# A gated graph layer on one core: the state rows and the results travel in two halves, on two DMA queues

## The chip, the cores and the metric

The kernel runs on one core of a Trainium2 chip. The metric is the device time of one execution in microseconds (us). Before the change it is 899.93 us, the median of three runs (899.42 to 900.1).

## What is computed

`x` is 8192 x 128, `adj` is 8192 x 8192, all float32. The reference, cut to its core:

```python
agg = adj @ x
msg = relu(agg @ W_msg.T + b_msg)
gi  = msg @ W_ih.T + b_ih          # three blocks of 128: r, z, n
gh  = x @ W_hh.T + b_hh            # three blocks of 128: r, z, n
r, z = sigmoid(i_r + h_r), sigmoid(i_z + h_z)
n   = tanh(i_n + r * h_n)
out = layernorm(x + (1 - z) * n + z * x)
```

Nearly all of the work is `adj @ x`: 268 MB of `adj` are read once, and each 32-bit product is made of several TensorE passes over a high and a low part of the operands.

## The kernel before, in words

**Tiles and pieces.** The 8192 rows are done in 16 tiles of 512. In a tile, `adj` comes in four chunks of 4 MB (`q` = 0 to 3) into `raw`, which has two slots; a chunk holds four pieces, so a tile has 16 pieces (`s` = 0 to 15). A slot is free for its next chunk when VectorE has turned the four pieces in it.

**Who does what in a piece.** DVE turns the piece with 32 x 32 blocks into `turned`, a ring of four (L348). ACT rounds it into `high` (L545), one of two buffers. POOL subtracts to get `low` (L699); one 512-column block in some pieces is left to DVE (L356), after ACT has copied `high` into PSUM (L555). PE multiplies: `turned` with the whole `x` (L776), then `high` with `x_low` and `x_high` (L781, L782), and one piece later `low` with `x_high` (L793). Tiles accumulate in `ps_even` and `ps_odd` by turns. `x` is kept in SBUF as high and low parts from the start.

**The gated unit and the norm of a tile** are spread as extra instructions over the pieces of the next tile (`gru(u, s)`). ACT copies `agg` from PSUM at s = 3 (L641), and PE's matmul with `W_msg` waits for it (L833). The norm comes last: DVE's statistics at s = 14, POOL's `rstd` and `shift`, and at s = 15 four ACT instructions that write the result `y` (L605, one per quarter `h` of the rows). On ACT the next instruction is then piece 0 of the following tile: its L545, for which PE waits at L781.

**The two queues.** SP issues nothing but DMAs. ACT issues DMAs too, between its compute instructions, from the same instruction stream. Each 4 MB chunk goes as four transfers of 1 MB, two on SP's queue (L257, partitions 0 to 63) and two on ACT's (L523, partitions 64 to 127). Both are issued when the slot has been turned: on SP by a wait of its own, on ACT in `next_chunk`, which stands ahead of the rounding of pieces 3, 7, 11 and 15. DVE starts on a chunk when both queues' parts have landed (`raw_in`).

**The rows of x and the result.** The gated unit needs the tile's own 512 rows of `x`, 256 KB, with partition p holding rows 4p to 4p + 3 (`rows[p, h, :]`, 2 KB that lie together in HBM). SP loads them in `load_rows(t)` (L265 to L269), behind chunk 0 of tile t, once PE has turned those of the tile before (`state_turned`). PE needs them at s = 10 of tile t (L806). SP stores the result of tile u in `store(u)` (L271 to L273): it waits for the four L605 (`normed`), and then issues one transfer of 256 KB, again 2 KB per partition. The wait for its landing (`stored`) is DVE's, at s = 9 of the next use of that buffer (L386), and again in the last tile (L426). The last tile's result has four transfers of its own, `store_quads`, and is not touched by the change.

```python
def load_rows(t):                                   # SP, L265
    if not isinstance(t, int) or t:
        sp.wait_ge(state_turned, t)
    sp.dma_start(rows[:, :, :], rows_v[t]).then_inc(rows_in, 16)

def store(u):                                       # SP, L271
    sp.wait_ge(normed, QUADS * (u + 1))
    sp.dma_start(out_v[u], y).then_inc(stored, 16)
```

Of the kernel before, what the change touches and what calls it, by code (L numbers as in the profile page):

```python
# [5 lines left out]
def gated_graph_layer(nc, x, adj, w_msg, b_msg, w_ih, w_hh, b_ih, b_hh, out):  # L6
# [28 lines left out]
    QUADS = P // LANES  # L35
# [74 lines left out]
    with ctx:  # L110
# [125 lines left out]
        def _(sp):  # L236
# [28 lines left out]
            def load_rows(t):  # L265

                if not isinstance(t, int) or t:
                    sp.wait_ge(state_turned, t)
                sp.dma_start(rows[:, :, :], rows_v[t]).then_inc(rows_in, 16)  # L269

            def store(u):  # L271
                sp.wait_ge(normed, QUADS * (u + 1))
                sp.dma_start(out_v[u], y).then_inc(stored, 16)  # L273
# [35 lines left out]
            sp.wait_ge(stored, 16 * (TILES - 1 + QUADS))  # L309
# [3 lines left out]
        def _(ve):  # L313
# [63 lines left out]
            def gru(u, s):  # L377
# [5 lines left out]
                if s == 9:  # L383
                    ve.wait_ge(r_done, u + 1)
                    if not isinstance(u, int) or u:
                        ve.wait_ge(stored, 16 * u)  # L386
                    nc.vector.scalar_tensor_tensor(mixed, ps_r[:, :], 1.0, half_hn,
                                                   ALU.add, ALU.mult).then_inc(gated, 1)
# [26 lines left out]
            def last_gru():  # L415
# [10 lines left out]
                ve.wait_ge(stored, 16 * LAST)  # L426
# [75 lines left out]
        def _(act):  # L502
# [22 lines left out]

            def next_chunk(t, s, last):

                q, k = divmod(s, PIECES_CHUNK)
                if k == PIECES_CHUNK - 1:
                    act.wait_ge(piece_turned, PIECES * t + s + 1)  # L530
                    if q + RAW < CHUNKS:
                        load_chunk(t, q + RAW)
                    elif not last:
                        load_chunk(t + 1, q + RAW - CHUNKS)
# [40 lines left out]
            def gru(u, s, odd):  # L575
# [25 lines left out]
                if s == 15:  # L601

                    act.wait_ge(shift_done, u + 1)
                    for h in range(QUADS):
                        nc.scalar.activation(y[:, h, :], ps_m[:, h * D:(h + 1) * D], ACT.Identity,  # L605
                                             bias=shift[:, h:h + 1], scale=rstd[:, h:h + 1]).then_inc(normed, 1)

# [52 lines left out]
            load_chunk(0, 1)  # L660
            for s in range(PIECES):
# [3 lines left out]
                early(0, s)  # L665
                if s == PIECES - 1:
                    act.wait_ge(bias_done, 3)
            with act.Fori(1, TILES - 2, 2) as pair:
                for odd in (1, 0):
                    t = pair + 1 - odd  # L670
                    for s in range(PIECES):
# [4 lines left out]
                        early(t, s)  # L676
            for s in range(PIECES):
# [78 lines left out]
        def _(pe):  # L756
# [47 lines left out]
            def early(t, s):  # L804
                if s == 10:
                    pe.wait_ge(rows_in, 16 * (t + 1))  # L806
# [125 lines left out]
```

## Time and profile before

| | |
|---|---|
| median of three runs | 899.93 us |
| the profiled execution's own time | 899.06 us |
| its span, first to last instruction | 897.3 us |
| outside the span | 1.8 us |
| PE, DVE, ACT, POOL busy | 860.6, 785.2, 617.1, 785.5 us |
| mean rate of the DMAs over the span | 314 GB/s |
| granted TensorE clock, mean | 0.992 of full speed |

The busy times say which engine has least room; PE's are modelled ends of pipelined matmuls, so they tell where PE waits, and not how well it is used. ACT's and SP's queues appear as ACTq and SPq: those rows are the sequencer issuing, and are not counted as busy time of the engine. Where a time of a DMA "to landing" is given, it runs from its issue to the last of its semaphore increments.

### The profile page before, as it was taken

What the parts mean: (1) busy time and instruction counts of PE and PEld (TensorE: products, weight loads), DVE (VectorE), ACT (ScalarE), POOL (GpSimd) and SP (SyncE); (2) the same over time, 40 slices, a digit from 0 to 9 for tenths busy, and PEclk for the clock granted to TensorE, in tenths of its full rate; (3) what the DMA queues carried; (4) which work ended last, traced back from release to release, by engine and by line L of the source; (5) the groups of instructions that cost most, each with busy time, mean ns of one, the idle gap of its engine ahead of it and who ended that gap; (6) DMA issues with size and microseconds to landing.
All of it is one profiled execution on the core that took longest, in us unless ns stands there. A gap on an engine that the chain in (4) does not pass through costs nothing.

```text
span 897.3 us, 12427 instructions
## 1 busy us (share of the span) xinstructions
PE 860.6 (96%) x3372; PEld 624.8 (70%) x3372; DVE 785.2 (88%) x738; ACT 617.1 (69%) x647; POOL 785.5 (88%) x330
## 2 busy tenths in 40 slices
PE   3889998999999999999999999999999999999995
PEld 1457676777777777777777777777777777777774
DVE  3688898898989899898989989898898989899793
ACT  1356766677776777767677777767777676777773
POOL 3579898799998989999898999989899998989992
PEclk9899999999999999999999999999999999999998
DMA  9999999899999999999999999999999999999930
GB/s 253 355 339 330 297 340 326 281 334 329 321 355 332 328 308 342 332 312 360 329 329 311 342 337 323 344 330 330 305 334 333 315 366 320 340 311 340 325 95 24
DMA packets 151741, 281.68 MB, mean 314 GB/s; under 512 B 5031, under 2 KB 18734, under 8 KB 151726
## 3 DMA queue, kind: packets, MB, share of 16 engines
q1 hardware_dynamic: 78454, 144.98, 49.4%
q10 hardware_dynamic: 73272, 136.52, 45.3%
q8 instruction: 7, 0.11, 0.1%
q14 instruction: 8, 0.07, 0.0%
HBM read 277.29 MB, written 4.19 MB: 314 GB/s over the span
## 4 chain that ended last, share of the span: by engine, by line
PE 86%; DMA 4%; DVE 3%; ACTq 2%; POOL 1%; ACT 1%; issue 1%; POOLq 0%; DVEq 0%
PE ps_odd L781 10%; PE ps_odd L793 10%; PE ps_odd L782 10%; PE ps_even L781 10%; PE ps_even L782 10%; PE ps_even L793 10%; PE ps_odd L776 8%; PE ps_even L776 8%; DMA raw<-in_adj 4%; DVE turned L348 2%; PE ps_m L833 2%; POOL low L699 1%; ACT high L545 1%; ACTq L505 1%; PE ps_z L800 1%
## 5 line engine op out<-in xcount | busy, mean ns | idle before, releaser
L699 POOL TENSOR_TENSOR low<-turned,high 128x1024 fp32r<-128x1024 f32 (+1 forms) x256 | 754.2, 2966 | 80.4 <-PE ps_odd L793 28.8
L348 DVE STREAM_TRANSPOSE turned<-raw 128x2048 f32<-128x2048 f32 x256 | 581.7, 2292 | 76.1 <-DMA raw<-in_adj 73.6
L545 ACT ACTIVATE high<-turned 128x1536 fp32r<-128x1536 f32 (+1 forms) x256 | 408.5, 1596 | 193.5 <-POOL low L699 111.7
L781 PE MATMUL ps_even<-high,x_low 128*128 128x512 f32 x384 | 193.3, 503 | 2.2 <-ACT high L545 2.2
L781 PE MATMUL ps_odd<-high,x_low 128*128 128x512 f32 x384 | 193.6, 504 | 0.1
L782 PE MATMUL ps_even<-high,x_high 128*128 128x512 f32 x384 | 152.4, 397 | 0.0
L555 ACT ACTIVATE ps_high<-high 128x512 f32<-128x512 f32 x192 | 116.0, 604 | 51.1 <-DVE low L356 40.8
L782 PE MATMUL ps_odd<-high,x_high 128*128 128x512 f32 x384 | 151.0, 393 | 0.0
L356 DVE TENSOR_TENSOR low<-turned,ps_high 128x512 fp32r<-128x512 f32 x192 | 125.2, 652 | 5.4 <-PE ps_even L793 3.7
L793 PE MATMUL ps_odd<-low,x_high 128*128 128x512 f32 x384 | 109.2, 392 | 1.2 <-POOL low L699 1.2
L793 PE MATMUL ps_even<-low,x_high 128*128 128x512 f32 x384 | 109.1, 392 | 0.0
L776 PE MATMUL ps_even<-turned,x_whole 128*128 128x512 f32 x192 | 100.0, 602 | 6.6 <-DVE turned L348 6.6
L781 PEld LDWEIGHTS ps_even<-high,x_low 128*128 128x128 f32 x384 | 72.9, 190 | 44.7 <-issue 22.4
L781 PEld LDWEIGHTS ps_odd<-high,x_low 128*128 128x128 f32 x384 | 72.1, 188 | 38.2 <-issue 24.3
L776 PE MATMUL ps_odd<-turned,x_whole 128*128 128x512 f32 x192 | 98.0, 591 | 0.0
L782 PEld LDWEIGHTS ps_odd<-high,x_high 128*128 128x128 f32 x384 | 72.3, 188 | 36.4 <-issue 24.7
L782 PEld LDWEIGHTS ps_even<-high,x_high 128*128 128x128 f32 x384 | 73.0, 190 | 35.0 <-issue 22.8
L793 PEld LDWEIGHTS ps_odd<-low,x_high 128*128 128x128 f32 x384 | 72.0, 188 | 17.8 <-POOL low L699 1.7
L793 PEld LDWEIGHTS ps_even<-low,x_high 128*128 128x128 f32 x384 | 72.4, 189 | 16.3
L776 PEld LDWEIGHTS ps_even<-turned,x_whole 128*128 128x128 f32 x192 | 35.9, 192 | 15.6 <-issue 8.1
L776 PEld LDWEIGHTS ps_odd<-turned,x_whole 128*128 128x128 f32 x192 | 35.6, 189 | 7.5
L605 ACT ACTIVATE work<-ps_m,shift,rstd 128x128 f32<-128x128 f32 x60 | 22.4, 453 | 0.0
(145 smaller groups left out, 600.0 us busy)
## 6 DMA issues: line engine op xcount, KB each, us to landing
raw<-in_adj SPq DMA_DIRECT2D x126, 1024.0 KB, 12.3
raw<-in_adj ACTq DMA_DIRECT2D x126, 1024.0 KB, 13.4
rows<-in_x SPq DMA_DIRECT2D x16, 256.0 KB, 10.0
out<-work SPq DMA_DIRECT2D x15, 256.0 KB, 9.3
raw<-in_x ACTq DMA_DIRECT2D x8, 256.0 KB, 10.3
raw<-in_x SPq DMA_DIRECT2D x8, 256.0 KB, 9.1
raw<-in_adj SPq DMA_DIRECT2D x4, 512.0 KB, 13.0
raw<-in_adj ACTq DMA_DIRECT2D x4, 512.0 KB, 13.8
```

What stands on the lines that cost most here:

```text
L348: nc.vector.transpose(dst, src).then_inc(piece_turned, 1)
L356: nc.vector.tensor_tensor(lows_of[s % HALVES][:, b * ROWS:(b + 1) * ROWS], turned[:, s % RING, b, :], ps_high[:, :], ALU.subtract).then_in ...
L505: act.dma_start(x_stage[LANES * h:LANES * (h + 1), x_blocks(q), :], x_v[h, :, x_blocks(q), :]).then_inc(x_in[q], 16)
L545: nc.scalar.activation(highs[s % HALVES][:, 0:n * ROWS], turned[:, s % RING, 0:n, :].rearrange("p b r -> p (b r)"), ACT.Copy).then_inc(hig ...
L555: nc.scalar.activation(ps_high[:, :], highs[s % HALVES][:, b * ROWS:(b + 1) * ROWS].bitcast(fp32), ACT.Copy).then_inc(high_copied, 1)
L605: nc.scalar.activation(y[:, h, :], ps_m[:, h * D:(h + 1) * D], ACT.Identity, bias=shift[:, h:h + 1], scale=rstd[:, h:h + 1]).then_inc(norm ...
L699: nc.gpsimd.tensor_tensor(lows_of[s % HALVES][:, 0:n], turned[:, s % RING, :, :].rearrange("p b r -> p (b r)")[:, 0:n], highs[s % HALVES][ ...
L776: nc.tensor.matmul(ps[:, :], x_whole[:, s // PER, s % PER, :], turned[:, s % RING, SPLIT, :], start=start, stop=False)
L781: nc.tensor.matmul(ps[:, :], x_block(x_low, x_low_last, s, b), rhs, start=False, stop=False)
L782: last = nc.tensor.matmul(ps[:, :], x_block(x_high, x_high_last, s, b), rhs, start=False, stop=False)
L793: last = nc.tensor.matmul(ps[:, :], x_block(x_high, x_high_last, s, b), lows_of[s % HALVES][:, b * ROWS:(b + 1) * ROWS], start=False, stop ...
L833: nc.tensor.matmul(ps_m[:, :], w_msg_t[:, :], agg, start=True, stop=True).then_inc(msg_mm, 1)
```

## The change: halves on two queues

The rows of `x` (`h` = 0, 1) and the first half of the result stay on SP's queue. The other half (`h` = 2, 3) of both goes on ACT's. Per partition each half is 1 KB in place of 2 KB. On ACT, `load_rows(0)` comes behind the first chunk loads, and `load_rows(t + 1)` at the end of piece 14 of tile t; ACT has waited for `state_turned` at piece 13 already, so there is no new wait there. `store(u)` on ACT stands right behind the four L605, at the end of piece 15, with a wait for all four of them. All counts of `rows_in` and `stored` double.

```diff
@@ SP @@
-                sp.dma_start(rows[:, :, :], rows_v[t]).then_inc(rows_in, 16)
+                sp.dma_start(rows[:, 0:HALVES, :], rows_v[t, :, 0:HALVES, :]).then_inc(rows_in, 16)
             def store(u):
                 sp.wait_ge(normed, QUADS * (u + 1))
-                sp.dma_start(out_v[u], y).then_inc(stored, 16)
+                sp.dma_start(out_v[u, :, 0:HALVES, :], y[:, 0:HALVES, :]).then_inc(stored, 16)
...
-            sp.wait_ge(stored, 16 * (TILES - 1 + QUADS))
+            sp.wait_ge(stored, 16 * (HALVES * LAST + QUADS))
@@ VectorE, gru s == 9 and last_gru @@
-                        ve.wait_ge(stored, 16 * u)
+                        ve.wait_ge(stored, 16 * HALVES * u)
...
-                ve.wait_ge(stored, 16 * LAST)
+                ve.wait_ge(stored, 16 * HALVES * LAST)
@@ ScalarE @@
+            def load_rows(t):
+                act.dma_start(rows[:, HALVES:QUADS, :], rows_v[t, :, HALVES:QUADS, :]).then_inc(rows_in, 16)
+
+            def store(u):
+                act.wait_ge(normed, QUADS * (u + 1))
+                act.dma_start(out_v[u, :, HALVES:QUADS, :], y[:, HALVES:QUADS, :]).then_inc(stored, 16)
...
                     for h in range(QUADS):
                         nc.scalar.activation(y[:, h, :], ps_m[:, h * D:(h + 1) * D], ACT.Identity,
                                              bias=shift[:, h:h + 1], scale=rstd[:, h:h + 1]).then_inc(normed, 1)
+                    store(u)
...
             load_chunk(0, 1)
+            load_rows(0)
...
                 early(0, s)
+                if s == PIECES - 2:
+                    load_rows(1)
...
                         early(t, s)
+                        if s == PIECES - 2:
+                            load_rows(t + 1)
@@ TensorE @@
-                    pe.wait_ge(rows_in, 16 * (t + 1))
+                    pe.wait_ge(rows_in, 16 * HALVES * (t + 1))
```

## Rows read from the trace of the kernel before

**Rows 1.** The page: the chain that ended last, by engine.
```profile
PE 86%; DMA 4%; DVE 3%; ACTq 2%; POOL 1%; ACT 1%; issue 1%; POOLq 0%; DVEq 0%
```

**Rows 2.** Windows of 50 us: busy us per engine, then TensorE clock, DMA share, GB/s.
```profile
130.00:180.00 50.00, 47.46 (x178) 33.98 (x177) 43.11 (x42) 34.31 (x37) 41.71 (x19) 0.97 0.93 309
480.00:530.00 50.00, 50.00 (x200) 36.68 (x199) 47.13 (x44) 37.32 (x40) 46.87 (x20) 1.00 1.01 342
```

**Rows 3.** Waits of PE from 34 to 180 us: total us, times, longest.
```profile
PE ps_m L833 <- ACT work L641: 3.7, 2, 2.4
```

**Rows 4.** Timeline of PE, those two waits: start, us, what, idle before.
```profile
98.68 1.12 PE L833 MATMUL ps_m<-work,w_msg_t 128*128 128x512 f32 x2 [1.28 <-ACT work L641]
...
154.04 1.12 PE L833 MATMUL ps_m<-work,w_msg_t 128*128 128x512 f32 x2 [2.41 <-ACT work L641]
```

**Rows 5.** Timeline of ACT and its queue, from piece 14 to the next tile's piece 0.
```profile
398.11 1.48 ACT L545 ACTIVATE high<-turned 128x1536 fp32r<-128x1536 f32 x1
400.40 0.94 ACTq L523 DMA_DIRECT2D raw<-in_adj  x2
401.54 1.92 ACT L545 ACTIVATE high<-turned 128x2048 fp32r<-128x2048 f32 x1 [1.95 <-issue]
...
404.03 1.50 ACT L605 ACTIVATE work<-ps_m,shift,rstd 128x128 f32<-128x128 f32 x4
405.42 1.49 ACT L545 ACTIVATE high<-turned 128x1536 fp32r<-128x1536 f32 x1
```

**Rows 6.** Timeline of SP's queue at the same boundary.
```profile
405.70 0.37 SPq L273 DMA_DIRECT2D out<-work  x1
```

**Rows 7.** Timeline of PE: its first matmul with that piece 0.
```profile
407.88 0.80 PE L781 MATMUL ps_odd<-high,x_low 128*128 128x512 f32 x1
```

**Rows 8.** Timelines of ACT and PE: piece 0 at two later boundaries.
```profile
667.26 1.50 ACT L545 ACTIVATE high<-turned 128x1536 fp32r<-128x1536 f32 x1
...
669.32 0.80 PE L781 MATMUL ps_even<-high,x_low 128*128 128x512 f32 x1
...
719.77 1.50 ACT L545 ACTIVATE high<-turned 128x1536 fp32r<-128x1536 f32 x1
...
721.67 0.80 PE L781 MATMUL ps_odd<-high,x_low 128*128 128x512 f32 x1
```

**Rows 9.** Timeline of ACT and its queue: a DMA is issued under a running instruction.
```profile
79.46 1.48 ACT L545 ACTIVATE high<-turned 128x1536 fp32r<-128x1536 f32 x1
80.60 0.92 ACTq L523 DMA_DIRECT2D raw<-in_adj  x2
```

**Rows 10.** Timelines of ACT and the queues: the longest issues, and ACT's first piece.
```profile
26.79 2.28 SPq L269 DMA_DIRECT2D rows<-in_x  x1
...
29.44 1.49 ACT L545 ACTIVATE high<-turned 128x1536 fp32r<-128x1536 f32 x1 [7.43 <-DVE turned L348]
...
148.64 2.00 ACTq L523 DMA_DIRECT2D raw<-in_adj  x2
```

**Rows 11.** The page's DMA issues, ACT's chunks: count, KB each, median us to landing.
```profile
raw<-in_adj ACTq DMA_DIRECT2D x126, 1024.0 KB, 13.4
```

**Rows 12.** Timeline of DVE: it waits for chunks 0 and 1 of a tile.
```profile
402.00 4.50 DVE L348 STREAM_TRANSPOSE turned<-raw 128x2048 f32<-128x2048 f32 x2 [0.59 <-DMA raw<-in_adj]
...
415.11 2.31 DVE L348 STREAM_TRANSPOSE turned<-raw 128x2048 f32<-128x2048 f32 x1 [2.45 <-DMA raw<-in_adj]
```

**Rows 13.** Windows, columns as in rows 2: 1 KB packets, a gap, 2 KB packets.
```profile
24.00:29.00 5.00, 2.36 (x6) 0.76 (x4) 4.80 (x8) 0.00 (x0) 0.00 (x0) 0.99 1.10 348
...
410.00:411.00 1.00, 1.00 (x6) 0.83 (x5) 1.00 (x1) 0.89 (x2) 1.00 (x1) 1.00 1.05 381
401.00:402.00 1.00, 1.00 (x5) 0.66 (x4) 0.41 (x1) 0.46 (x1) 0.92 (x3) 1.00 0.50 59
```

**Rows 14.** Timelines of ACT and PE: the first piece of chunk 1.
```profile
418.13 1.50 ACT L545 ACTIVATE high<-turned 128x1536 fp32r<-128x1536 f32 x1 [0.65 <-POOL low L699]
...
421.00 0.80 PE L781 MATMUL ps_odd<-high,x_low 128*128 128x512 f32 x1
```

## The prediction, made before the change was timed

> **What bounds the kernel now.** I read the chain that ended last first: it is 86% PE and 4% DMA [rows 1]. Next the windows of 50 us. From 180 to 872 us PE has no idle time in any of them, as in the window from 480 us, while the one from 130 us shows 2.54 us without PE [rows 2]. The DMA engines are nearly as full, with a share of 0.93 and 1.01 [rows 2], so the queues must be read closely too. Third come PE's waits: between 34 and 180 us the largest total is 3.7 us in two waits for ACT's copy of `agg` [rows 3], 1.28 us at 98.68 and 2.41 us at 154.04 [rows 4]; from 180 to 872 us the view lists none. So a delay counts from 180 us on only where it is longer than the time by which its product is early at PE. A gain counts only ahead of 154 us, and at most the 3.69 us of those two waits.
>
> **Step 1, half of the store on ACT's stream.** It adds one wait and one issue per tile, for the stores of tiles 0 to 14. Behind it on ACT is L545 of the next tile's piece 0; for that wait PE (L781), POOL's L699 and DVE's L356 by way of ACT's copy. At the boundary at 404 us the four L605 end at 404.03 + 1.50 = 405.53, and L545 starts at 405.42, under the tail of the last one [rows 5]. With the change ACT must see all four counts. SP, which waits for the same counts today, issues at 405.70 and takes 0.37 [rows 6]. After a chunk's issue, 400.40 + 0.94 = 401.34, ACT's next instruction starts 0.20 later, at 401.54 [rows 5]. So L545 would start at 405.70 + 0.37 + 0.20 = 406.27, 0.85 us later than now. It ends at 405.42 + 1.49 = 406.91 today, and PE takes it at 407.88 [rows 5, 7]: 0.97 us early. The delay fits, with 0.1 us to spare.
>
> There are 14 such boundaries ahead of a tile's piece 0. In seven of them ACT already sits idle by 0.3 to 0.7 us behind the L605, so the delay is 0.1 to 0.4 and costs nothing. In seven there is no such idle time, and the delay is 0.7 to 0.85. Five of these have 0.9 or more to spare. Two have less: 669.32 - (667.26 + 1.50) = 0.56 and 721.67 - (719.77 + 1.50) = 0.40 [rows 8]. They lose 0.85 - 0.56 = 0.29 and 0.85 - 0.40 = 0.45. Term: **+0.75 us**. The first boundary, at 140 us, has only 0.05 to spare and would lose 0.2, but PE stands idle at 154.04 anyway [rows 4], so that is covered. Next on ACT after piece 0 is piece 1, which waits more than a microsecond for POOL today, so the delay ends there. The lower bound of this term is 0 (the two tight places came from chunks that landed late in this execution, and needn't recur). For the upper bound I take 0.3 us more in each of the seven boundaries without idle time, +2.9 us in all, since 0.1 us to spare is about what such a sum can be wrong by, and an issue can take longer: two issues of a chunk took 2.00 us once in place of 0.94 [rows 5, 10].
>
> The last ACT store, of tile 14, comes at 876 us, and ACT's next work waits for PE until past 880: nothing.
>
> **Step 2, half of the rows' load on ACT's stream.** It has no wait. It stands behind L545 of piece 14. ACT's sequencer issues under a running instruction: the chunk issue at 80.60 began while L545, 79.46 + 1.48 = 80.94, was running [rows 9]. At the boundary above, L545 of piece 14 runs from 398.11 to 399.59, and the chunk issue that comes next is at 400.40, held by DVE [rows 5]. An issue of 0.37 and its register instructions fit below that cover. Were the cover gone, it would cost what step 1's issue costs, 0.6 us. The very first, `load_rows(0)`, took 2.28 us on SP from 26.79, since four chunk transfers stood ahead of it; on ACT it would end at about 29.1 plus 0.2, and ACT's first piece starts at 29.44 [rows 10]. It fits by 0.1, and PE has a wait of 3 us for a chunk at 47 us that takes up any loss. Term: 0, upper bound 0.5.
>
> SP loses nothing by the halves: it issues as many DMAs as before and waits for the same counts.
>
> **Step 3, what the queues carry.** The bytes are the same. DVE waits for the later of the two queues' parts of a chunk, and this is ACT's: its chunk transfers land after 13.4 us [rows 11]. Today, when SP's part of chunk 0 is done, SP's queue still holds 256 KB of rows, and these share the engines with the rest of ACT's part; the same holds for the store and chunk 1. DVE waits 0.59 and 2.45 us for these two chunks [rows 12]. With halves, 128 KB of them stand behind ACT's part on ACT's own queue. At 381 GB/s [rows 13] those are 0.131 MB / 381 = 0.34 us by which such a chunk can land earlier. The bytes then come behind it, ahead of the next chunk on the engines, where there is a gap: from 401 to 402 us they moved 59 GB/s [rows 13]. Only ahead of 154 us does that reach the end. Chunk 0 of tiles 1 and 2 stands in the chain to the two waits of rows 4, one behind the other. Two times 0.34 is -0.68; I take **-0.6**, as part of the bytes will not find a gap. Bounds: 0 (the bytes only move to the next chunk) and -1.3 (two more chunks of the chain gain too).
>
> This is where the Trainium skill speaks against the change. "DMA: Bandwidth & Descriptors", section Rules for kernel authors, says that spreading DMAs over the issuing engines for bandwidth doesn't help, as all run on the same 16 DMA engines and interleave. By that rule alone this term would be 0 and the sum 0.6 us higher; the total rate in this trace agrees with it, and only the order of the bytes within it is what my term rests on.
>
> **Step 4, smaller packets.** Rows and result make 256 packets of 1 KB where there were 128 of 2 KB, each way. While the first half chunks came in 1 KB packets the engines moved 348 GB/s, against 381 with 2 KB [rows 13]. For 0.524 MB per tile that is 1.51 - 1.38 = 0.13 us of the DMA engines' time. In the steady part the gap of rows 13 hides it. Ahead of 154 us three tiles' rows are in the chain: 3 x 0.07 = **+0.2 us**. Bounds: 0 and, should a 1 KB packet take the time of one of 2 KB, 3 x 0.69 = +2.
>
> **Sum** against the profiled execution's own 899.06 us: 0.75 - 0.6 + 0.2 = +0.35, 899.4. The median of the runs stands 0.87 above that execution, so the forecast is 900.3 us. This is no change: about 0.2%, 1.8 us, is what a measurement of this kernel can tell.
>
> **The rivals.** *The wait on ACT reaches PE at most boundaries.* For it: seven boundaries have only 0.1 us to spare beyond my 0.85. Against it: every part of the 0.85 is read from rows at the same place. It decides from a delay of L545 of 0.95 us. At 1.2 us it costs 0.25 to 0.3 in five, 0.65 and 0.8 in two, about +2.9 with these; 902.6 us. If ACT's issue there took 1.1 us more each time, as once in rows 10, it would be 1.0 in seven and 0.3 in seven, +9, 909 us. Chance 0.15.
>
> *The early waits go.* If chunks 0 and 1 of the first tiles land earlier by enough to bring ACT's copy of `agg` forward by 2.4 us, PE gains up to 3.69 us [rows 4]: 899.93 - 3.7 = 896.2 us. For it: PE has nothing else to wait for there, and 1.1 of the 2.41 us is one long issue that may fall elsewhere [rows 10]. Against it: 0.34 us per chunk is what the bytes allow. Chance 0.12.
>
> *The DMA engines become the bound.* If packets of 1 KB took the time of 2 KB, each tile would need 1.38 us more of them. For it: their share of 1.01 [rows 2]. Against it: the gap of rows 13, and DVE's 2.45 us at chunk 1, which PE does not feel now. It decides once chunk 1 lands about 2 us later than now: its first piece waits 0.65 us for POOL on ACT, and is then 421.00 - (418.13 + 1.50) = 1.37 us early at PE [rows 14]. With all of it exposed in 12 tiles: +16, 916 us; with half, 908. Chance 0.04.
>
> **How the numbers follow.** The forecast's case has 0.69, of which 0.03 lies over +1.8 us. Faster by over 0.2% is the second rival, 0.12. Slower by over 0.2% is 0.15 + 0.04 + 0.03 = 0.22. Within 0.2%: 0.66. The range takes the forecast's bounds, from 900.3 - 1.9 = 898.4 (both losses zero, and the larger gain in part) to 903.6, which is the upper bound of step 1 with the first rival at its mild end, and some of step 4. The rivals at 896.2 and above 905 are left out.
>
> **What the changed profile would show.** L545 of piece 0 starts 0.7 to 0.8 us after the end of the L605, and the idle time before it is put down to the issue; PE has still no wait for it from 180 to 660 us. If PE shows a wait of 0.1 us or more at most boundaries, step 1 failed. ACT's issue of its half of the rows lies under L545 of piece 14, and the chunk issue behind it is held by DVE as before. DVE's waits for chunks 0 and 1 shrink by about 0.3 us each; if they don't, step 3 failed. PE's two early waits sum to 2.8 to 3.5 us. The forecast is wrong if ACT's issue behind the L605 takes much over 0.4 us, or if half transfers land later than whole ones did.

## The result, and the profile after

The changed kernel takes 902.66 us (median of 15 runs, 900.27 to 908.86), the kernel before 899.42 us beside it (15 runs). The ratio is 1.0048, with a 95% interval of 1.0032 to 1.0065: slower by 0.5%. The forecast was 900.3 us and no change. The median lies inside the range of 898.4 to 903.6, but the chance of 0.22 for slower is where it fell.

The page of the changed kernel. Its own time is 901.1 us. Of the queues (q1 is SP's, q10 ACT's) the columns are packets, MB and the share of the 16 engines' span; of the groups they are busy us and mean ns, then the idle time before and its releaser.

```profile
span 899.3 us, 12530 instructions
PE 862.9 (96%) x3372; PEld 622.6 (69%) x3372; DVE 784.8 (87%) x738; ACT 615.5 (68%) x647; POOL 785.4 (87%) x330
...
q1 hardware_dynamic: 78454, 140.92, 48.3%
q10 hardware_dynamic: 77736, 140.59, 47.2%
...
PE 67%; DMA 9%; DVE 8%; issue 6%; POOL 4%; ACT 3%; ACTq 2%; DVEq 0%; POOLq 0%
...
L348 DVE STREAM_TRANSPOSE turned<-raw 128x2048 f32<-128x2048 f32 x256 | 581.6, 2291 | 83.6 <-DMA raw<-in_adj 81.9
...
raw<-in_adj SPq DMA_DIRECT2D x126, 1024.0 KB, 12.4
raw<-in_adj ACTq DMA_DIRECT2D x126, 1024.0 KB, 13.3
...
rows<-in_x SPq DMA_DIRECT2D x16, 128.0 KB, 10.0
rows<-in_x ACTq DMA_DIRECT2D x16, 128.0 KB, 4.1
```

The busy times stand as before. The chain has changed: PE had 86% of it [rows 1] and has 67% now, and DMA went from 4% to 9%. So a transfer that was not in the chain may now hold some part of the run. The shares alone prove little: a second profile of the kernel before has 82% and 2%, and the kernel with ACT's store in two transfers, below, has 61% and 11% at a ratio of 1.0009. ACT's chunk transfers as a whole land no later (13.3 us, and 13.4 in [rows 11]), so it cannot be all of them. PE's waits between 180 and 872 us say where to look; before there were none there (1.3 us in three waits in its second profile).

```profile
PE ps_odd L789 <- DVE turned L348: 1.4, 1, 1.4
PE ps_m L846 <- ACT work L649: 1.4, 1, 1.4
PE ps_odd L794 <- ACT high L552: 0.8, 2, 0.5
PE ps_even L794 <- ACT high L552: 0.2, 1, 0.2
```

The new line numbers: L552 is the rounding (L545 before), L612 the norm (L605), L531 ACT's store, L527 its load of rows, L789, L794 and L806 are PE's L776, L781 and L793, L649 and L846 the copy of `agg` and the matmul that waits for it (L641, L833), L712 POOL's L699. The timeline puts three of these waits within 13 us of each other:

```profile
173.87 0.86 SPq L257 DMA_DIRECT2D raw<-in_adj  x2
...
174.16 0.86 ACTq L523 DMA_DIRECT2D raw<-in_adj  x2
...
193.32 4.51 DVE L348 STREAM_TRANSPOSE turned<-raw 128x2048 f32<-128x2048 f32 x2 [4.64 <-DMA raw<-in_adj]
...
195.68 1.13 PE L789 MATMUL ps_odd<-turned,x_whole 128*128 128x512 f32 x2 [1.42 <-DVE turned L348]
197.33 0.50 PE L794 MATMUL ps_odd<-high,x_low 128*128 128x512 f32 x1 [0.52 <-ACT high L552]
207.90 1.12 PE L846 MATMUL ps_m<-work,w_msg_t 128*128 128x512 f32 x2 [1.41 <-ACT work L649]
```

This is chunk 0 of tile 3. ACT issues its part 0.29 us behind SP's. The chunk has landed after 19.2 us, DVE stands 4.64 us for it, and PE is without work for 1.42 us ahead of the chunk's first piece, for 0.52 ahead of the pass with `high`, and for 1.41 at 207.90, for the copy of `agg` of tile 2. The three waits of PE sum to 3.35 us. In the window from 180 to 230 us PE is idle for 3.57 us, where before it was never idle. The profiled execution of before had lost 2.41 us at 154 us instead [rows 4], which this one did not, so the two profiled spans differ by only 2.0 us. None of this stands in the prediction.

### The profile page after: what moved, and what is told of

It reads as the page before. It is cut to its first block, busy times and chain, and to the rows that moved or that the text cites. A ratio compares the mean times of both kernels' runs of the same rounds, so it can differ in the third digit from the quotient of the medians.

```text
span 899.3 us, 12530 instructions
## 1 busy us (share of the span) xinstructions
PE 862.9 (96%) x3372; PEld 622.6 (69%) x3372; DVE 784.8 (87%) x738; ACT 615.5 (68%) x647; POOL 785.4 (87%) x330
## 4 chain that ended last, share of the span: by engine, by line
PE 67%; DMA 9%; DVE 8%; issue 6%; POOL 4%; ACT 3%; ACTq 2%; DVEq 0%; POOLq 0%
PE ps_odd L794 9%; PE ps_odd L806 8%; PE ps_odd L795 8%; DMA raw<-in_adj 8%; PE ps_even L806 7%; PE ps_even L794 7%; PE ps_even L795 7%; PE ps_odd L789 7%; PE ps_even L789 6%; DVE turned L348 5%; POOL low L712 3%; ACT high L552 2%; PE ps_m L846 1%; DVE low L356 1%; DMA raw<-in_x 1%
## 5 line engine op out<-in xcount | busy, mean ns | idle before, releaser
L712 POOL TENSOR_TENSOR low<-turned,high 128x1024 fp32r<-128x1024 f32 (+1 forms) x256 | 754.1, 2964 | 83.1 <-PE ps_odd L806 30.1
L348 DVE STREAM_TRANSPOSE turned<-raw 128x2048 f32<-128x2048 f32 x256 | 581.6, 2291 | 83.6 <-DMA raw<-in_adj 81.9
L552 ACT ACTIVATE high<-turned 128x1536 fp32r<-128x1536 f32 (+1 forms) x256 | 407.9, 1594 | 186.4 <-POOL low L712 93.9
L794 PE MATMUL ps_even<-high,x_low 128*128 128x512 f32 x384 | 192.2, 501 | 2.2 <-ACT high L552 2.0
L794 PE MATMUL ps_odd<-high,x_low 128*128 128x512 f32 x384 | 192.0, 500 | 1.7 <-ACT high L552 1.5
L806 PE MATMUL ps_odd<-low,x_high 128*128 128x512 f32 x384 | 109.1, 392 | 1.4 <-POOL low L712 1.4
L806 PE MATMUL ps_even<-low,x_high 128*128 128x512 f32 x384 | 109.3, 392 | 0.4 <-DVE low L356 0.4
L794 PEld LDWEIGHTS ps_even<-high,x_low 128*128 128x128 f32 x384 | 72.7, 189 | 47.0 <-issue 21.2
L789 PE MATMUL ps_even<-turned,x_whole 128*128 128x512 f32 x192 | 99.8, 601 | 5.4 <-DVE turned L348 5.4
L794 PEld LDWEIGHTS ps_odd<-high,x_low 128*128 128x128 f32 x384 | 72.1, 188 | 43.9 <-issue 21.9
L789 PE MATMUL ps_odd<-turned,x_whole 128*128 128x512 f32 x192 | 98.1, 592 | 1.4 <-DVE turned L348 1.4
L806 PEld LDWEIGHTS ps_odd<-low,x_high 128*128 128x128 f32 x384 | 72.0, 188 | 17.9 <-POOL low L712 1.8
L806 PEld LDWEIGHTS ps_even<-low,x_high 128*128 128x128 f32 x384 | 72.1, 188 | 16.9 <-DVE low L356 0.8
L789 PEld LDWEIGHTS ps_even<-turned,x_whole 128*128 128x128 f32 x192 | 35.7, 190 | 14.0 <-issue 6.6
L789 PEld LDWEIGHTS ps_odd<-turned,x_whole 128*128 128x128 f32 x192 | 35.5, 189 | 9.3 <-DVE turned L348 1.9
L612 ACT ACTIVATE work<-ps_m,shift,rstd 128x128 f32<-128x128 f32 x60 | 22.3, 451 | 0.0
## 6 DMA issues: line engine op xcount, KB each, us to landing
raw<-in_adj ACTq DMA_DIRECT2D x126, 1024.0 KB, 13.3
```

The source lines that it names most:

```text
L348: nc.vector.transpose(dst, src).then_inc(piece_turned, 1)
L552: nc.scalar.activation(highs[s % HALVES][:, 0:n * ROWS], turned[:, s % RING, 0:n, :].rearrange("p b r -> p (b r)"), ACT.Copy).then_inc(hig ...
L712: nc.gpsimd.tensor_tensor(lows_of[s % HALVES][:, 0:n], turned[:, s % RING, :, :].rearrange("p b r -> p (b r)")[:, 0:n], highs[s % HALVES][ ...
L789: nc.tensor.matmul(ps[:, :], x_whole[:, s // PER, s % PER, :], turned[:, s % RING, SPLIT, :], start=start, stop=False)
L794: nc.tensor.matmul(ps[:, :], x_block(x_low, x_low_last, s, b), rhs, start=False, stop=False)
L806: last = nc.tensor.matmul(ps[:, :], x_block(x_high, x_high_last, s, b), lows_of[s % HALVES][:, b * ROWS:(b + 1) * ROWS], start=False, stop ...
```

## The experiments

The expectations name theories by letter. **A**: ACT's wait and issue behind the norm delay piece 0 until PE feels it (the first rival). **B**: the bytes fall otherwise on the queues, so chunks land at other times (step 3). **C**: packets of 1 KB cost more time of the DMA engines than forecast (step 4 and the third rival). **D**: it is the use of both queues. **E** came after the second batch: the added instructions move all later ones in ACT's stream, and at one place of the stream ACT stands still in the middle of an issue. Ratios are to the kernel before of the same batch (medians 898.3 to 898.9 us), with the 95% interval behind them. Where an edit changes counts as well, or the same thing in several places, the diff is cut to its core, and `...` marks what is left out.

### First batch: one part at a time

**Rows in halves, the store whole on SP.** The changed kernel with

```diff
-                sp.dma_start(out_v[u, :, 0:HALVES, :], y[:, 0:HALVES, :]).then_inc(stored, 16)
+                sp.dma_start(out_v[u], y).then_inc(stored, 16)
...
@@ ScalarE @@
-                    store(u)
```

> Only the rows of x go in halves on two queues; the result goes whole on SP as before. Theory A (the wait for the norm on ACT costs the time, as its sequencer stands still there and runs its issue and register instructions one after the other behind the last L605): as before, 899.4 us, within 0.2%, and piece 0 of a tile starts within 0.1 us of the end of the L605 where it did so before. Theory B (the queues: 1 KB packets and 128 KB more of rows on ACT's queue, which lands last, make chunks late): 1 to 4 us over before, with later landings of ACT's chunk 1.

Measured: 1.0019 (1.0001 to 1.0037).

**The store in halves, the rows whole on SP.** The changed kernel with

```diff
-                sp.dma_start(rows[:, 0:HALVES, :], rows_v[t, :, 0:HALVES, :]).then_inc(rows_in, 16)
+                sp.dma_start(rows[:, :, :], rows_v[t]).then_inc(rows_in, 16)
@@ ScalarE @@
...
-                        if s == PIECES - 2:
-                            load_rows(t + 1)
...
```

> Only the result goes in halves on two queues; the rows go whole on SP as before. Theory A: nearly all of the change's loss, 2 to 5 us over before, with piece 0 starting 0.8 us (inside the loop's body) and 1.1 us (across the loop's edge) behind the last L605. Theory B: at most half of it, under 2 us.

Measured: 1.0031 (1.0013 to 1.0049).

**The store behind piece 0.** In the change, ACT rounds piece 0 of the next tile first:

```diff
                                              bias=shift[:, h:h + 1], scale=rstd[:, h:h + 1]).then_inc(normed, 1)
+                    if not isinstance(u, int):
+                        round_high(u + 2, 0, False)
                     store(u)
...
```

> The whole change, but ACT rounds piece 0 of the next tile ahead of its half of the store (in all but the last tile), so that nothing urgent stands behind the wait. Theory A: back to before, 899.4 us within 0.2%, or up to 1 us below it. Theory B: as the change, 3 to 4 us over before.

Measured: 1.0058 (1.0040 to 1.0076), as slow as the change although the rounding no longer stands behind the store. That speaks against A as the cause.

**Both halves on SP**, the kernel before with

```diff
-                sp.dma_start(out_v[u], y).then_inc(stored, 16)
+                for k in range(HALVES):
+                    hs = slice(k * HALVES, (k + 1) * HALVES)
+                    sp.dma_start(out_v[u, :, hs, :], y[:, hs, :]).then_inc(stored, 16)
...
```

and the rows in the same way.

> Rows and result in halves of 1 KB per partition, both halves on SP's queue, nothing added on ACT: this has the smaller packets and the added transfers alone. Theory A: as before within 0.2% (0.13 us more of the DMA engines' time per tile, hidden). Theory B in its form of dear packets: 2 us or more over before.

Measured: 1.0029 (1.0008 to 1.0051), with nothing added on ACT. The intervals of the parts overlap; no single part has the whole 0.48%.

### Second batch: the wait and the packets by themselves

**Only the wait**, the kernel before with

```diff
                                              bias=shift[:, h:h + 1], scale=rstd[:, h:h + 1]).then_inc(normed, 1)
+                    act.wait_ge(normed, QUADS * (u + 1))
```

> The kernel before with one thing added: ACT waits for its four L605 before it goes on to the next tile. No DMA is changed. Theory A (the standstill of ACT's sequencer costs time): 1 us or more over before if the wait alone is enough; by the rows of the change's profile piece 0 would start 0.35 us (in the body) and 0.7 us (at the loop's edge) behind the last L605, under the 0.97 us it has to spare, so with the issue left out A itself gives 0 to 1 us. Theory C (packets of 1 KB take the DMA engines more time, and chunks come late in some tiles): exactly as before, within 0.2%.

Measured: 1.0010 (0.9999 to 1.0022).

**Halves by partition.** The whole change, but partitions 0 to 63 go on SP's queue and 64 to 127 on ACT's, so that packets stay at 2 KB:

```diff
-                act.dma_start(out_v[u, :, HALVES:QUADS, :], y[:, HALVES:QUADS, :]).then_inc(stored, 16)
+                act.dma_start(out_v[u, P // 2:P], y[P // 2:P]).then_inc(stored, 16)
...
```

> The whole change, but the halves are cut by partition (0 to 63 on SP, 64 to 127 on ACT) so that every packet is 2 KB again, and there are as many packets as before. Theory C: the loss is gone or nearly, under 0.2% over before, and the DMA engines' total time falls back from 860 to about 851 us. Theory A: as the change, 3 to 4 us over before. Theory D (two rows' transfers on both queues at once make chunks late, whatever their packets): as the change.

Measured: 1.0040 (1.0021 to 1.0059). The loss stays with 2 KB packets, so C is not what makes most of it.

**Quarters on SP**, 512 bytes per packet: the kernel with both halves on SP, with `range(QUADS)` and `k:k + 1`.

> Rows and result in quarters of 512 B per partition, all on SP: four times the packets of before, nothing added on ACT. Theory C: a larger dose, 6 us or more over before (three times the added packets of the change), and 20 us or more of added time of the DMA engines. Theory A: as before within 0.2%.

Measured: 1.0066 (1.0042 to 1.0091). This is clear of the kernel before, and small packets are all that was changed besides the number of transfers. The page of this kernel, queues q1 (SP) and q10 (ACT), with packets, MB and share of the 16 engines' span:

```profile
q1 hardware_dynamic: 91846, 144.98, 50.9%
q10 hardware_dynamic: 73272, 136.52, 45.6%
```

and the page of the kernel before, run a second time:

```profile
q1 hardware_dynamic: 78454, 144.98, 49.7%
q10 hardware_dynamic: 73272, 136.52, 45.5%
```

The bytes are the same, and the packets take 96.5% of a span of 901.6 us in place of 95.2% of 895.4: 870 against 852 us of the engines' time. In the packet records between 60 and 870 us a packet of 2 KB takes 98 ns in the mean, one of 1 KB 57, and one of 512 bytes 36. So two of 1 KB cost 114 ns where one of 2 KB costs 98. The 98 is nearly all of packets of `adj`; of those of 1 KB, the rows' take 65 (rows only) and the result's 49 (store only).

**ACT's store in two transfers**, which doubles what A's issue costs:

```diff
-                act.dma_start(out_v[u, :, HALVES:QUADS, :], y[:, HALVES:QUADS, :]).then_inc(stored, 16)
+                for k in range(2):
+                    p = slice(k * P // 2, (k + 1) * P // 2)
+                    act.dma_start(out_v[u, p, HALVES:QUADS, :], y[p, HALVES:QUADS, :]).then_inc(stored, 16)
```

> The change, with ACT's half of the store issued as two transfers of 64 partitions each (1 KB packets, as many as in the change): one more issue behind the wait, about 0.55 us. Theory A: piece 0 is late by 1.4 to 1.8 us against 0.97 to spare, 0.5 to 0.8 us lost at most boundaries, 6 to 10 us over the change (909 to 913 us). Theory C: within 1.5 us of the change.

Measured: 1.0009 (0.9990 to 1.0029). From 246 us on, piece 0 now starts 1.56 to 1.88 us behind the norm in place of 0.81 to 1.14, and the kernel isn't slower than the change. So A isn't the main cause. It isn't free either, as the part on step 1 shows.

### Third batch: two controls and what was left

**The change again, and the kernel before again**, each without an edit.

> The change as it is, once more, beside a control: how far its ratio repeats from chip to chip. All theories: 1.0048 as measured before, 2 to 6 us over before. If it is under 1.002 the first measurement's size belongs to its chip or its placement in memory.

> The kernel before against itself, as a control of what a comparison of this kind can tell: 1.000, within 0.15%.

Measured: the change 1.0074 (1.0056 to 1.0093), the kernel before 1.0013 (0.9995 to 1.0031). The loss is real, and a kernel set against itself can come out 0.13% off.

**Halves by partition, both on SP** (the kernel with both halves on SP, cut as `hs = slice(k * P // 2, (k + 1) * P // 2)` over the partitions):

> Rows and result as two transfers of 64 partitions each, both on SP: 2 KB packets, as many as before, only more transfers, nothing on ACT. Theory C (packets): as before, within 0.15%. Theory D (halves on both queues at once) : as before too, since one queue has them; with e6_by_partition at 1.004 that puts the loss on the second queue. If it is 1.002 or more, the number of transfers costs by itself.

Measured: 1.0007 (0.9988 to 1.0025). An additional transfer per direction on SP costs nothing that can be seen.

**No stores of tiles 0 to 14**, the kernel before with

```diff
-                    if q == 2:
-                        store(t - 2)
...
```

DVE's wait for their landing becomes one for the norm.

> The kernel before without the stores of tiles 0 to 14 (only the last tile's result is written), DVE's wait for them replaced by one for the norm: 3.9 MB and some 10 us of the DMA engines' time less. Theory C says that the time follows the DMA engines' load at 0.3 to 0.5 us per us (e4: 2.6 for 6, e7: 6 for 20): 3 to 5 us under before. If PE alone bounds the kernel: under 1 us.

Measured: 1.0006 (0.9986 to 1.0025). Leaving the stores out gains nothing that can be seen, where C had expected 3 to 5 us.

### What the slowest kernels have in common

The table has, for every kernel of the first three batches, how far ACT's issue of chunk 0 of tile 3 stands behind SP's, when the chunk has landed after SP's issue, DVE's wait for it, and PE's idle time from 180 to 230 us, all in us.

| kernel | ACT behind SP | landed | DVE waits | PE idle | ratio |
|---|---|---|---|---|---|
| before | 0.01 | 16.1 | 1.6 | 0.0 | |
| before again | 0.01 | 16.0 | 1.5 | 0.3 | 1.0013 |
| wait only | 0.01 | 16.7 | 1.0 | 0.8 | 1.0010 |
| no stores | 0.01 | 16.1 | 1.6 | 1.0 | 1.0006 |
| partition halves on SP | 0.01 | 15.8 | 1.3 | 1.2 | 1.0007 |
| rows only | 0.01 | 15.8 | 1.3 | 1.3 | 1.0019 |
| halves on SP | -0.01 | 16.2 | 1.7 | 1.8 | 1.0029 |
| quarters on SP | 0.00 | 15.6 | 1.1 | 1.2 | 1.0066 |
| store only | 0.01 | 15.8 | 1.3 | 0.6 | 1.0031 |
| ACT's store in two | 0.01 | 16.5 | 2.0 | 1.0 | 1.0009 |
| **the change** | **0.29** | **19.2** | **4.6** | **3.6** | 1.0048 |
| **the change again** | **0.29** | **19.0** | **4.5** | **3.4** | 1.0074 |
| **store behind piece 0** | **0.29** | **19.1** | **4.6** | **3.7** | 1.0058 |
| **by partition** | **0.31** | **18.9** | **4.3** | **2.6** | 1.0040 |

Apart from the quarters, with their packets, the four highest ratios are those with the late issue. It isn't all of the loss: store only (1.0031) and halves on SP (1.0029) lie above 1 with their intervals and have no late issue. What delays it is in ACT's own instructions for that line. The changed kernel, L523 from 172 to 176 us (count, min/median/max ns, first and last start):

```profile
L523 ACTq FUSED_REGOPS  x2: 37/51/65, 173.7 to 174.5; - x2
L523 ACTq MOVE raw<-in_adj x2: 29/29/29, 174.1 to 174.6; - x2
L523 ACTq DMA_DIRECT2D raw<-in_adj x2: 323/354/384, 174.2 to 174.6; - x2
...
DMA to landing us min/median/max: 12.3/15.4/18.4
```

and the kernel before, run again, from 171 to 175 us:

```profile
L523 ACTq FUSED_REGOPS  x2: 37/48/60, 173.0 to 173.5; - x2
L523 ACTq MOVE raw<-in_adj x2: 29/29/29, 173.1 to 173.6; - x2
L523 ACTq DMA_DIRECT2D raw<-in_adj x2: 363/387/411, 173.1 to 173.7; - x2
...
DMA to landing us min/median/max: 9.2/12.4/15.5
```

In both, the issue of one transfer is a register instruction, a move and the DMA. In the changed kernel the first of them starts at 173.7 and lasts 0.07 us, and the move comes only at 174.1: the sequencer does nothing for 0.30 us, and no wait stands between the two. In the kernel before the two are 0.1 us apart. Counted from 0, the DMA is number 320 of ACT's records in all four kernels with the late issue, and 309, 310, 314, 315 or 323 in the others; the stop is right ahead of the move, number 319. That is theory E.

### Fourth and fifth batch: moving the place

**The kernel before with eleven tiny copies on ACT ahead of tile 0**, into a tile of their own, so that this issue becomes number 320 too:

```diff
             nc.scalar.activation(bias[:, :], ps_m[:, 3 * D:3 * D + 7], ACT.Copy).then_inc(w_done, 1)
+            for k in range(11):
+                nc.scalar.activation(spare[:, k:k + 1], ident[:, 0:1], ACT.Copy)
```

> The kernel before with 11 tiny ACT copies (of 1 column, into a spare tile) ahead of tile 0, where ACT is idle. 
Measured: 1.0024 (1.0000 to 1.0048). Its timeline, with lines moved by one:

```profile
174.27 0.86 SPq L258 DMA_DIRECT2D raw<-in_adj  x2
...
174.56 0.86 ACTq L524 DMA_DIRECT2D raw<-in_adj  x2
...
194.07 2.31 DVE L349 STREAM_TRANSPOSE turned<-raw 128x2048 f32<-128x2048 f32 x1 [4.71 <-DMA raw<-in_adj]
```

None of the change is in this kernel, and it has the late issue (0.29), the landing (19.5 us), DVE's wait (4.71) and PE's idle time from 180 to 230 us (3.35). The signature is made by the place alone. Its ratio can't be told from 1, nor from the change's 1.0048; 0.0024 are 2.2 us.

**The change with eight such copies** (`range(8)`):

> The change with 8 such copies, so that the stop falls on other instructions. Theory E: chunk 0 of tile 3 lands after about 16 us, DVE's wait for it is under 2.5 us, and the time is some 2 us less than the change's: 1.5 to 3.5 us over before. Otherwise as the change, 4 to 6 us over before.

Measured: 1.0002 (0.9979 to 1.0026). ACT's issue is 0.01 behind SP's, DVE waits 1.23 us and PE is idle for 1.13. E had expected less, 1.5 to 3.5 us over before.

**The same with the store behind piece 0**, and **the same by partition as well**:

> As e3_store_late (ACT rounds piece 0 ahead of its half of the store), with the 8 copies too. Theory E with theory A for the first tiles (ACT's wait costs 1.8 us between tiles 1 and 2, where piece 0 has nothing to spare): both losses are gone, and what is left are the 1 KB packets: 0 to 2.5 us over before. If it stays 4 us or more over before, something else costs.

> As the last one, and the halves cut by partition, so that packets are 2 KB again. Theories A, C and E together leave nothing: as before, 0.999 to 1.0015.

Measured: 0.9990 (0.9968 to 1.0011) and 0.9982 (0.9961 to 1.0002), with 1.4 and 1.5 us of PE's idle time there. The latter is the lowest ratio of this study (898.1 us, 898.92 before). Its interval touches 1, and a control without an edit gave 1.0013, so it isn't shown to beat the kernel before. It does beat the change, and the same edits, each alone and without the copies, gave 1.0058 and 1.0040.

**The change a third time, and with three copies, in one batch** (`range(3)`):

> The changed kernel a third time, so that it stands in the same batch as its twin with three copies. E (the place of ACT's instructions in its stream): chunk 0 of tile 3 is issued by ACT 0.25 us or more behind SP, lands 18.5 us or more after the issue, DVE waits 4 us or more for it, and the ratio to before is 1.004 to 1.0075. If those rows show no late issue this time, E's signature is not fixed by the program.

> The change with three tiny copies on ACT ahead of tile 0, in place of eight: the issue of chunk 0 of tile 3 then is ACT's recorded instruction number 323, the same as in the kernel whose ACT store went in two transfers (1.0009). E: no stop within that issue, landing 15 to 17 us, DVE's wait 0.5 to 2.5 us, ratio 0.9985 to 1.002, and clearly below the change of the same batch (its interval's upper end below the other's lower end). A, C and D (the wait on ACT, the packets, the two queues): nothing of theirs is changed, so the same ratio as the change, 1.004 to 1.0075.

Measured: 1.0041 (1.0015 to 1.0067) and 1.0021 (1.0002 to 1.0040). The rows came out as E says, but the two ratios are not clearly apart, as I had expected them to be, and 1.0021 lies just above my range. The timeline of the kernel with three copies shows why:

```profile
121.78 0.86 SPq L258 DMA_DIRECT2D raw<-in_adj  x2
...
122.07 0.86 ACTq L524 DMA_DIRECT2D raw<-in_adj  x2
...
139.09 4.50 DVE L349 STREAM_TRANSPOSE turned<-raw 128x2048 f32<-128x2048 f32 x2 [2.51 <-DMA raw<-in_adj]
...
176.66 0.86 SPq L258 DMA_DIRECT2D raw<-in_adj  x2
...
176.67 0.92 ACTq L524 DMA_DIRECT2D raw<-in_adj  x2
...
192.24 4.51 DVE L349 STREAM_TRANSPOSE turned<-raw 128x2048 f32<-128x2048 f32 x2 [0.77 <-DMA raw<-in_adj]
```

At 176 us the late issue is gone, and so is the long wait. But there is more than one such place. In the change, a stop also falls into the issue of chunk 0 of tile 2, between its two transfers, and is harmless:

```profile
120.86 0.86 SPq L257 DMA_DIRECT2D raw<-in_adj  x2
...
120.86 1.14 ACTq L523 DMA_DIRECT2D raw<-in_adj  x2
...
136.15 4.51 DVE L348 STREAM_TRANSPOSE turned<-raw 128x2048 f32<-128x2048 f32 x2 [0.49 <-DMA raw<-in_adj]
```

Three copies move it ahead of the first transfer: ACT issues 0.29 us late there, the chunk takes 17.0 us, and DVE waits 2.51. PE is idle for 2.10 us from 130 to 180 us, where the three profiles of the change lost 0.5 to 1.3 and the eight copies 0.77. So three copies buy off one stop with another.

## Why the prediction was wrong

**The step that failed is step 2**, and with it the sum: "An issue of 0.37 and its register instructions fit below that cover. [...] Term: 0". I costed the added instructions where they stand, and took every other instruction of ACT as unmoved. Nothing shows that they cost anything where they stand (the first and longest, 2.40 us from 26.23, is over at 28.63, ahead of ACT's first piece at 28.79). But they and step 1's move all that follows in ACT's stream, and a stop of 0.30 us falls ahead of ACT's first transfer of one chunk: DVE waits 4.64 us for it in place of 1.59, and PE has 3.57 us of idle time from 180 to 230 us in place of none.

The runs with this issue late are the change (1.0048, 1.0074, 1.0041), the store behind piece 0 (1.0058) and the partition halves (1.0040). The change without it is at 1.0009 (store in two), 1.0021 (three copies) and 1.0002 (eight). The means of the change are 1.0054 and 1.0011: 0.0043 x 899 = 3.9 us. The window from 180 to 230 us holds 2.3 to 2.9 of these (3.4 to 3.6 us idle against 0.7 to 1.1). PE's starts say the same: from its first matmul of tile 2 to that of tile 4 it takes 109.7 us in the mean of the six profiles with this issue late (108.5 to 111.3), and 107.2 in the other fourteen (105.9 to 108.8, which is the first profile of before, with its 2.41 us at 154). These 2.5 us are about what the kernel before with eleven copies lost (2.2). Where the rest of the 3.9 comes from isn't settled, and with intervals of 0.2% on each ratio it may be nothing. Without the stop the change comes out at about 0.1%, which this measurement can't tell from no change, and which the forecast said.

**Step 1: right in kind, its size too small.** The boundary at 404 us, and the one at 457, in the changed kernel:

```profile
404.56 1.49 ACT L612 ACTIVATE work<-ps_m,shift,rstd 128x128 f32<-128x128 f32 x4
406.22 0.39 ACTq L531 DMA_DIRECT2D out<-work  x1
407.18 1.49 ACT L552 ACTIVATE high<-turned 128x1536 fp32r<-128x1536 f32 x1 [1.13 <-PE ps_even L795]
...
456.72 1.49 ACT L612 ACTIVATE work<-ps_m,shift,rstd 128x128 f32<-128x128 f32 x4
458.38 0.40 ACTq L531 DMA_DIRECT2D out<-work  x1
459.02 1.50 ACT L552 ACTIVATE high<-turned 128x1536 fp32r<-128x1536 f32 x1 [0.81 <-DVE turned L348]
```

The issue takes 0.39 to 0.40, as forecast (0.37). But L552 starts 1.13 us behind the norm at every second boundary and 0.81 at the others, where I had 406.27 - 405.53 = 0.74. The 0.20 between issue and next instruction was read in the middle of a body. Behind a wait, the register instructions and waits ahead of piece 0, and at every second boundary the loop's branch, stand in line: 459.02 - 458.78 = 0.24 and 407.18 - 406.61 = 0.57. Before they ran under the norm. The wait without the issue (only the wait) gives 0.24 and 0.57.

In the view of waits PE hardly feels it: from 180 to 872 us its waits for L552 sum to 1.0 us, 0.52 behind the late chunk, 0.22 at 190.76 for the last piece of tile 2, and 0.32 at 514.09; the kernel before, run again, also has 1.0 us. But that view counts only what is left when the matmul before has ended, and those ends are modelled. The starts show more. The kernel before and the changed one, at the same boundary:

```profile
512.00 1.02 PE L776 MATMUL ps_odd<-turned,x_whole 128*128 128x512 f32 x2
512.46 0.80 PE L781 MATMUL ps_odd<-high,x_low 128*128 128x512 f32 x1
513.10 0.40 PE L782 MATMUL ps_odd<-high,x_high 128*128 128x512 f32 x1
```

```profile
512.75 1.02 PE L789 MATMUL ps_odd<-turned,x_whole 128*128 128x512 f32 x2
514.09 0.53 PE L794 MATMUL ps_odd<-high,x_low 128*128 128x512 f32 x1 [0.32 <-ACT high L552]
514.45 0.40 PE L795 MATMUL ps_odd<-high,x_high 128*128 128x512 f32 x1
```

From the start of piece 0's first matmul (L776) to that of its first L782 are 1.10 us, at all 14 boundaries of the kernel before. Here it is 1.70: L552 ended at 514.03, and PE took it 0.06 later. Five of the change's 13 boundaries other than the one with the late chunk are longer than 1.10, by 0.23 to 0.60. That makes 1.7 us, 1.5 of it from 180 us on; the change's other two profiles have 2.1 and 2.5 (1.8 and 2.2). With the store in two it is 4.5 (3.4). It is nothing in both profiles of the kernel before, with the halves on SP, and with the store behind piece 0, where no issue stands between norm and rounding. So the delay reaches PE. In this profile it does so at neither of the two places that I named (669 and 721), in the other two at both or one (0.26 at 672 and 0.57 at 725; 0.55 at 727). The term of +0.75 measured 1.5 to 2.2, within its upper bound of 2.9, and the first rival came true in part, at five to seven of 13 boundaries. That its mild figure, 902.6 us, is the median that was measured is luck. It was to come from this wait alone, and the store behind piece 0, which doesn't have it, is as slow as the change.

In the times this cost doesn't stand clear of the noise. With the wait and the issue on ACT, and no late chunk at tile 3, the ratios are 1.0009, 1.0021 and 1.0002; without either 0.9990 and 0.9982. The means differ by 0.0025, 2.2 us, at intervals of 0.2% on each. That the store in two, with 4.5 us, stays at 1.0009 isn't explained.

**Step 3: not seen.** At 404 us DVE's wait for chunk 0 shrank from 0.59 to 0.21, and the one for chunk 1 grew from 2.45 to 2.86 [rows 12]:

```profile
402.17 4.50 DVE L348 STREAM_TRANSPOSE turned<-raw 128x2048 f32<-128x2048 f32 x2 [0.21 <-issue]
...
415.76 4.50 DVE L348 STREAM_TRANSPOSE turned<-raw 128x2048 f32<-128x2048 f32 x2 [2.86 <-DMA raw<-in_adj]
```

The bytes moved from one chunk to the next, which is this term's other bound, 0. Taken whole, DVE waits 81.9 us for chunks, where the page of before has 73.6 (70.3 when run again). Here the trace sides with the rule of the Trainium skill that the prediction weighed ("DMA: Bandwidth & Descriptors", Rules for kernel authors): spreading DMAs over issuing engines brought no bandwidth (314 GB/s before, 313 now). That the rate before agrees with it, as the prediction says, is no evidence: one rate, with both queues in use, can't tell. PE's early waits did go in part, 0.53 us at 97 and none at 154, but the same holds for the kernel before run again (0.4), so the change isn't needed for it, and the second rival has nothing for it.

**Step 4: right in kind, too small.** I had 0.13 us of the DMA engines' time per tile. In the change the packets take 95.5% of 899.3 us, 859 us, against 852 with whole transfers: some 7 us, 0.4 per tile (with eight copies 95.2% of 897.6, 855, so 0.2). The packets' own means explain 2 x 128 x (114 - 98) ns / 16 engines = 0.26 of it (128 packets of 2 KB each way, now 256 of 1 KB); the rest is within what the 2 KB packets differ from profile to profile (97.7 ns in the mean in the first profile of before and 98.3 in the change's, which is 0.3 per tile). So the term was mis-sized by a factor of two, and its upper bound of 1.38 is out. The dose shows in the time only at 512 bytes (1.0066 for 18 us); halves on SP had 1.0029 and the padded change 1.0002, so for 1 KB the runs don't settle a price.

## What to carry to other kernels

Instructions added to an engine that also issues DMAs are not costed by where they stand alone: compare, issue by issue, when the two queues' parts of one load are issued, since a load is as late as its later part. When a small regression has no wait in the parts that were edited, pad the instruction stream by a few harmless instructions, in the new kernel and in the old one: if the loss moves with the padding, it is a matter of place and says nothing about the idea. Count a delay behind a new wait with all register and branch instructions up to the next one that matters. And read whether the consumer feels it from the starts of its instructions, since a modelled end can cover a wait of half a microsecond.

## What was not expected of the hardware

Why 0.3 us of issue become 3 us of landing: chunk 0 of tile 3 lands after 16.0 us in the mean of the 14 profiles in which the two queues' issues stand together (15.3 to 16.7), and after 19.1 in the six in which ACT's is 0.3 us late (18.9 to 19.5). In the packet records of this chunk, ACT's packets begin about 2 us after its issue when the two are issued together, and 3.7 to 4.0 us after it when it is late; SP's begin 1.0 us after SP's issue in both cases. Why the order of issue decides so much isn't shown.
